# Convolution taps of two of eight heads moved from TensorE to VectorE and ScalarE in a gated delta-rule block

## What was changed

Positions 6 and 7 (heads 3 and 7) are taken out of the folded convolution: TensorE multiplies only by the plain weights (3 matmuls a side instead of 12). ScalarE copies the result into `raw` and writes the newest tap's product into the ring; VectorE adds the three older taps there, two instructions for each tap (one a side); ScalarE then applies SiLU in place (`curve`), and GpSimd squares after that. The visiting order within batches 2 to 7 begins with these two positions; their broadcast tap loads and folded weights go away, and four loads of 128x4 taps come in.

```diff
+APART = (6, 7)
+VISIT = (6, 7, 0, 1, 2, 3, 4, 5, 8)
 # order()
+    def apart(t, b, pos):
+        for j in range(TAPS - 2, -1, -1):
+            put(t + 1.6 + 1.0 * (TAPS - 2 - j), "conv", b, (pos, j))
+        put(t + 5.0, "curve", b, pos)
...
-        for pos in range(NSTEP):
-            put(at(pos), "begin", b, pos)
-            put((at(pos) + at(pos + 1)) / 2, "proj", b, pos)
+        for k, pos in enumerate(VISIT):
+            put(at(k), "begin", b, pos)
+            put((at(k) + at(k + 1)) / 2, "proj", b, pos)
+            if pos in APART:
+                apart((at(k) + at(k + 1)) / 2, b, pos)
+                if pos % 2:
+                    put(at(k + 1) + 7.0, "norm2", b, pos // 2)
...
-    project(3, lambda pos: START + 102.0 + 4.0 * pos if pos < 6 else -9.0 + 18.0 * (pos - 6))
+    project(3, lambda k: START + 102.0 + 4.0 * k if k < 6 else -9.0 + 18.0 * (k - 6))
 # ScalarE, proj()
+                if pos in APART:
+                    k = APART.index(pos)
...
+                        nc.scalar.activation(raw[:, k, :, 0:TAPS - 1], raw[:, k, :, BT:BT + TAPS - 1], ACT.Copy
+                                             ).then_inc(old_done, 1)
+                        act.wait_ge(old_done, conv_use[b, pos] + 1 - len(APART))
+                    nc.scalar.activation(raw[:, k, :, TAPS - 1:], proj_bank[n % 2][:, :].rearrange("p (w t) -> p w t", w=2),
+                                         ACT.Copy)
+                    for slot in range(2):
+                        last = nc.scalar.activation(batch_of(b, HEADS[pos])[:, :, slot, :], ps[:, :, slot, :], ACT.Copy,
+                                                    scale=tap_of[:, 2 * k + slot, TAPS - 1:TAPS])
+                    last.then_inc(silu_done, 1)
+                    return
                 nc.scalar.activation(batch_of(b, HEADS[pos]), ps, ACT.Silu, scale=1 / W_SCALE).then_inc(silu_done, 1)
+
+            def curve(b, pos):
+                act.wait_ge(conv_step[APART.index(pos)], NCONV * (b + 1))
+                kept = batch_of(b, HEADS[pos])
+                nc.scalar.activation(kept, kept, ACT.Silu, scale=1 / W_SCALE).then_inc(conv_done, 1)
 # VectorE
+            def conv(b, at):
+                pos, j = at
+                k = APART.index(pos)
+                dve.wait_ge(silu_done, proj_use[b, pos] + 1)
+                for slot in range(2):
+                    n = NCONV * b + 2 * (TAPS - 2 - j) + slot
+                    if j < TAPS - 2:
+                        dve.wait_ge(conv_step[k], n - 1)
+                    kept = batch_of(b, HEADS[pos])[:, :, slot, :]
+                    vec.scalar_tensor_tensor(out=kept, in0=raw[:, k, slot, j:j + BT].rearrange("p (n t) -> p n t", t=C),
+                                             scalar=tap_of[:, 2 * k + slot, j:j + 1], in1=kept,
+                                             op0=ALU.mult, op1=ALU.add).then_inc(conv_step[k], 1)
 # TensorE
             def taps_of(b, pos, slot):
-                for j in range(TAPS):
+                dst = proj_bank[proj_use[b, pos] % 2][:, slot * BT:(slot + 1) * BT]
+                js = range(TAPS - 1, TAPS) if pos in APART else range(TAPS)
+                for j in js:
                     for n, (w_part, x_part) in enumerate(PARTS):
...
```

More of the change, by code:

```diff
@@ L62 @@
 NSTEP = len(HEADS) + 1
+APART = (6, 7)
+VISIT = (6, 7, 0, 1, 2, 3, 4, 5, 8)
+WHOLE = tuple(pos for pos in range(NSTEP) if pos not in APART)
 LN_EXP = "natural_log_exp_and_others"
@@ L68 @@
     "proj": {"act": 1.6, "pool": 2.6},
+    "curve": {"pool": 0.8},
     "logs": {"dve": 1.0, "act": 1.5},
@@ L103, in put @@
         out.append((t, name, s, i))
+    def apart(t, b, pos):
+        for j in range(TAPS - 2, -1, -1):
+            put(t + 1.6 + 1.0 * (TAPS - 2 - j), "conv", b, (pos, j))
+        put(t + 5.0, "curve", b, pos)
     def project(b, at):
-        for pos in range(NSTEP):
-            put(at(pos), "begin", b, pos)
-            put((at(pos) + at(pos + 1)) / 2, "proj", b, pos)
-            if pos % 2:
-                put(at(pos + 1) + 2.5, "norm2", b, pos // 2)
+        for k, pos in enumerate(VISIT):
[5 more added lines that the diff above has]
+                    put(at(k + 1) + 7.0, "norm2", b, pos // 2)
+            elif pos % 2:
+                put(at(k + 1) + 2.5, "norm2", b, pos // 2)
         put(at(NSTEP) - 0.5, "logs", b, 0)
@@ L115, in steady @@
     def steady(t, span):
-        return lambda pos: t + span * pos / NSTEP
+        cost = [0.0]
+        for pos in VISIT:
+            cost.append(cost[-1] + (0.5 if pos in APART else 1.0))
+        return lambda k: t + span * cost[k] / cost[-1]
     def relate(t, s, j):
@@ L140, in finish @@
             put(t + at * scale, name, s, j)
+    first = START + 8.0
     for p in range(NSTEP // 2):
@@ L144, in order @@
             for k in range(2):
[L145 to L148, removed]
+                pos = 2 * p + k
+                if pos in APART:
+                    t = first + 40.8 + 1.4 * (2 * b + k)
+                    put(t, "begin", b, pos)
+                    put(t + 0.7, "proj", b, pos)
+                    apart(t + 0.7 + 2.4 * b, b, pos)
+                else:
+                    t = first + 3.4 * (4 * p + 2 * b + k)
+                    put(t, "begin", b, pos)
+                    put(t + 1.6, "proj", b, pos)
+            put(START + 57.5 + 5.0 * b if pos in APART else t + 6.5, "norm2", b, p)
     for b in range(2):
@@ L236, in post_ln_block @@
     on_pe = program(steps, "pe")
-    ring_use, proj_use, pair_use, logs_before = {}, {}, {}, {}
+    ring_use, proj_use, conv_use, pair_use, logs_before = {}, {}, {}, {}, {}
     for st in on_pe:
@@ L242, in post_ln_block @@
             proj_use[s, i] = len(proj_use)
+            if i in APART:
+                conv_use[s, i] = len(conv_use)
         elif name == "norm2":
             pair_use[s, i] = len(pair_use)
-            logs_before[s, i] = s if s >= 2 else 0
+            logs_before[s, i] = s if s >= 2 or i == max(APART) // 2 else 0
         if name in ("gate", "vals", "decay", "scores", "cross1", "cross2", "keys", "turn_o", "mix", "split",
@@ L273, in post_ln_block @@
         later = sb("later", [P, C])
-        w_taps = sb("w_taps", [P, NP, 2, TAPS, P], F16)
+        w_taps = sb("w_taps", [P, 2 * len(WHOLE), 2, TAPS, P], F16)
+        w_plain = sb("w_plain", [P, 2 * len(APART), 2, P], F16)
+        tap_of = sb("tap_of", [P, 2 * len(APART), TAPS])
+        raw = sb("raw", [P, len(APART), 2, TAPS - 1 + BT])
         wg16 = sb("wg16", [P, 2, HV], F16)
@@ L379, in post_ln_block @@
         silu_done, sq_done, n2_done = sem("silu_done"), sem("sq_done"), sem("n2_done")
+        conv_step = [sem(f"conv_step{k}") for k in range(len(APART))]
+        conv_done, old_done = sem("conv_done"), sem("old_done")
         ring_done = sem("ring_done")
@@ L407, in post_ln_block @@
         NCONST = 12
-        N_SMALL, N_W, N_MLP = 12, 3, 3
+        N_SMALL, N_W, N_MLP = 12 + 2 * len(APART), 3, 3
+        NCONV = 2 * (TAPS - 1)
         def side(hh):
@@ L420, in chunk_heads, with weight, kind @@
             return ap[:, c * HH:(c + 1) * HH]
+        def weight(pos, slot, part):
+            if pos in APART:
+                return w_plain[:, 2 * APART.index(pos) + slot, part, :]
+            return w_taps[:, 2 * WHOLE.index(pos) + slot, part, :, :].rearrange("p j c -> p (j c)")
+        def kind(pos, slot):
+            return 1 - slot if HEADS[pos] < HH else slot
         def batch_of(b, h):
@@ L469, in _ @@
             sp.dma_start(wo[:, :, :], Wo.rearrange("(a p) n -> p a n", p=P)).then_inc(ld_small, 16)
+            for k, pos in enumerate(APART):
+                for slot in range(2):
+                    conv = (conv_k, conv_q)[kind(pos, slot)]
+                    sp.dma_start(tap_of[:, 2 * k + slot, :], conv[HEADS[pos] * P:(HEADS[pos] + 1) * P, :]
+                                 ).then_inc(ld_small, 16)
             for n, s_n in enumerate((s0, s1, s2)):
@@ L477, in _ @@
             for pos, h in enumerate(HEADS):
+                if pos in APART:
+                    continue
                 for w, conv in enumerate((conv_k, conv_q)):
@@ L548, in _ @@
             nc.gpsimd.memset(ones[:, :], 1.0)
+            nc.gpsimd.memset(raw[:, :, :, 0:TAPS - 1], 0.0)
             nc.gpsimd.memset(eps[:, :], EPS)
@@ L603, in squares @@
                     return
-                pool.wait_ge(silu_done, proj_use[b, pos] + 1)
+                if pos in APART:
+                    pool.wait_ge(conv_done, conv_use[b, pos] + 1)
+                else:
+                    pool.wait_ge(silu_done, proj_use[b, pos] + 1)
                 if pair_use[b, pos // 2] > 0:
@@ L643, in _ @@
             for name, s, i in program(steps, "pool"):
-                if name == "proj":
+                if name == "curve":
                     squares(s, i)
+                elif name == "proj":
+                    if i not in APART:
+                        squares(s, i)
                     if s == 0 and i >= 1:
```

(56 more changed lines are left out.)

## What the kernel has to compute

```python
def _causal_dw_conv_silu(x, w):          # w: channels x 4 taps
    C = x.shape[-1]
    y = jax.lax.conv_general_dilated(jnp.swapaxes(x, 1, 2), w[:, None, :], window_strides=(1,),
                                     padding=[(KS - 1, 0)], feature_group_count=C)
    return jax.nn.silu(jnp.swapaxes(y, 1, 2))

q = _causal_dw_conv_silu(x @ Wq, conv_q).reshape(bsz, seq_len, H, KD)
k = _causal_dw_conv_silu(x @ Wk, conv_k).reshape(bsz, seq_len, H, KD)
v = _causal_dw_conv_silu(x @ Wv, conv_v).reshape(bsz, seq_len, H, VD)
q, k = _l2norm(q), _l2norm(k)
...
def step(state, inp):                    # a scan over the tokens
    retained = jnp.einsum('bhvk,bhk->bhv', state, k_t)
    ...
    state = a4 * (state - b4 * rk) + b4 * vk
    o_t = jnp.einsum('bhvk,bhk->bhv', state, q_t)
```

## The kernel as it stood

| what | before |
|---|---|
| time, median of 3 runs | 665.53 us |
| the profiled execution: its time, its span | 667.77 us, 666.0 us |
| mean granted TensorE clock | 0.944 |
| PE busy | 598.7 us (90%) |
| DVE busy | 348.7 us (52%) |
| ACT busy | 305.8 us (46%) |
| POOL busy | 151.3 us (23%) |
| the chain that ended last | PE 66%, DVE 16%, issue 9% |

### One profiled run, no edit

One profiled execution on the slowest core, in us unless ns is written; L12 is line 12 of the kernel. 1 busy time (PEld: TensorE's weight loads), 2 busy tenths in 40 slices (PEclk: granted clock), 3 DMA queues, 4 the chain that ended last, 5 costly groups with the idle time before them and its releaser, 6 DMA issues.

```text
span 666.0 us, 21542 instructions
## 1 busy us (share of the span) xinstructions
PE 598.7 (90%) x9350; PEld 510.1 (77%) x9350; DVE 348.7 (52%) x885; ACT 305.8 (46%) x533; POOL 151.3 (23%) x169
## 2 busy tenths in 40 slices
PE   4669999996999998999999997999989799999997
PEld 3558877885787887878788886787778587788886
DVE  0784504494254669644445687435447956435442
ACT  3343258331246644664566545555544225345343
POOL 1055735232222221113213220141221001001000
PEclk8699999998697999899899998998989979999999
DMA  5820001102000110210000102100001020000000
GB/s 176 224 65 1 3 1 18 49 2 57 10 14 10 21 39 10 52 24 2 19 11 14 45 10 44 31 2 19 10 10 49 10 57 19 10 2 10 10 10 6
DMA packets 49039, 19.58 MB, mean 29 GB/s; under 512 B 38064, under 2 KB 45488, under 8 KB 48944
## 3 DMA queue, kind: packets, MB, share of 16 engines
q1 hardware_dynamic: 48944, 18.20, 11.6%
HBM read 12.94 MB, written 5.24 MB: 27 GB/s over the span
## 4 chain that ended last, share of the span: by engine, by line
PE 66%; DVE 16%; issue 9%; ACT 3%; DMA 3%; POOL 2%; SPq 2%; DVEq 0%; POOLq 0%
PE bank L1185 18%; PE bank L1210 8%; PE bank L1375 5%; PE recur_ps L1323 5%; DVE prod L977 4%; PE bank L1220 4%; DVE unit L980 3%; PE bank L1255 3%; PE recur_ps L1311 2%; PE bank L1282 2%; PE bank L1246 2%; PE bank L1256 2%; PE recur_ps L1333 2%; PE recur_ps L1292 2%; PE recur_ps L1300 2%
## 5 line engine op out<-in xcount | busy, mean ns | idle before, releaser
L1185 PE MATMUL bank<-x,w_taps 128*128 128x256 f16 x1728 | 219.0, 282 | 9.0 <-DVE w_taps L892 5.9
L1185 PEld LDWEIGHTS bank<-x,w_taps 128*128 128x128 f16 x1728 | 165.9, 100 | 42.5 <-issue 11.1
L608 POOL TENSOR_TENSOR sq<-kq 128x512 f32<-128x512 f32 x64 | 69.0, 1078 | 284.5 <-ACT kq L707 267.0
L707 ACT ACTIVATE kq<-bank 128x512 f32<-128x512 f32 x64 | 38.2, 597 | 78.6 <-PE bank L1185 78.4
L1210 PE MATMUL bank<-x,w_taps 128*128 128x256 f16 x576 | 73.9, 275 | 0.0
L1210 PEld LDWEIGHTS bank<-x,w_taps 128*128 128x128 f16 x576 | 52.8, 98 | 7.8
L980 DVE TENSOR_TENSOR unit<-unit,prod 128x30 f32<-128x30 f32 (+14 forms) x120 | 46.6, 389 | 4.1
L999 DVE TENSOR_TENSOR keyd<-bank,dend 128x512 f32<-128x512 f32 x32 | 22.1, 690 | 44.0 <-PE bank L1282 43.8
L977 DVE TENSOR_TENSOR prod<-unit 128x30 f32<-128x30 f32 (+14 forms) x120 | 42.6, 355 | 2.1
L638 POOL TENSOR_TENSOR state_g<-state,decay_end 128x256 f32<-128x256 f32 x32 | 20.4, 637 | 101.6 <-DVE state L1028 101.6
L1100 DVE SCALAR_TENSOR_TENSOR h<-bank,h 128x512 f16<-128x512 f32 x32 | 22.0, 687 | 38.8 <-ACT h L801 33.4
(11 more groups left out here) (150 smaller groups left out, 943.3 us busy)
## 6 DMA issues: line engine op xcount, KB each, us to landing
kq<-in_L_attn_conv_k SPq DMA_DIRECT2D x8, 256.0 KB, 8.7
kq<-in_L_attn_conv_q SPq DMA_DIRECT2D x8, 256.0 KB, 9.2
scratch<-nmat SPq DMA_DIRECT2D x64, 32.0 KB, 1.7
unit<-scratch SPq DMA_DIRECT2D x4, 512.0 KB, 3.4
scratch<-unit SPq DMA_DIRECT2D x16, 128.0 KB, 2.2
umat<-scratch SPq DMA_DIRECT2D x64, 32.0 KB, 2.0
nmat<-in_L_attn_x SPq DMA_DIRECT2D x4, 256.0 KB, 3.5
xres<-in_L_attn_x SPq DMA_DIRECT2D x16, 64.0 KB, 1.9
```

The costliest lines, as they stand in the source:

```text
L608: nc.gpsimd.tensor_tensor(sq[:, pos % 2, :].rearrange("p (n t) -> p n t", t=2 * C), src, src, ALU.mult).then_inc(sq_done, 1)
L707: nc.scalar.activation(batch_of(b, HEADS[pos]), ps, ACT.Silu, scale=1 / W_SCALE).then_inc(silu_done, 1)
L1185: last = mm(proj_bank[proj_use[b, pos] % 2][:, slot * BT:(slot + 1) * BT], w_taps[:, 2 * pos + slot, w_part, j, :], x16[:, x_part, b * BT ...
```

## Measured

Run time went up by 2.5%.

The changed kernel takes 685.12 us (median of four runs, 681.34 to 685.47) against 666.87 us for the kernel before beside it: ratio of the mean times 1.0252, 95% interval 1.0192 to 1.0311. It is slower by about 17 us (13 to 21 by the interval), where 18 us of gain were forecast.

What follows compares the result with a forecast made beforehand. TensorE was taken to bound the kernel where batches 4 to 7 are projected. Saved: 18 (batches 4 to 7) + 13 (batches 0 to 2) - 5 (opening) - 4 (first inversion) - 4 (steady waits) = 18 us, giving 647 us, range 633 to 661.

Steps and rivals of the forecast that it cites:

- TensorE as the bound, and 31 us saved on the path: Projection: TensorE, busy 38.61 of 40 us, bounds batches 4 to 7; removed matmuls save 18 us there, 13 in batches 0 to 2.
- the 13 us of the opening: Batches 0 to 2: the matmuls removed from TensorE save 13 us, before some 5 us are taken off.
- the 18 us of the steady part: Batches 4 to 7: the matmuls removed from TensorE save 18 us, before 4 us of waits are taken off.
- Batch 3's saving is lost beside the first inversion, and its additions lengthen it by 4 us: Group 0's inversion: batch 3's 4.5 us saving is lost; its twelve additions, 5 us, partly fill gaps and cost 4 us.
- the 4.5 us: Batch 3, projected beside group 0's inversion: the TensorE time its removed matmuls save, taken as lost.
- The opening gives back about 5 us of its 13: Opening: the moved pair's norm waits for ScalarE writes, additions, activation and squares, shrinking the 13 us by some 5 us.
- 4 us for waits in the steady part: Steady part: VectorE waits for ScalarE's three writes, about 1.4 us, before the first addition; 4 us in all.
- its way to the other side: Additions (40 us) and waits hold up the state chain, half clock comes oftener: 675 us; slower by over 1% had 0.05.
- twelve late heads-and-batches: The places where the 96 additions and their waits were said to hold up the state chain, ending at 675 us.
- An addition's price: VectorE's tap additions: 0.42 us each, from the nearest profile row of that shape; twelve of them 5 us, 96 40 us.

## Review

### Why the prediction was wrong

**The main cause.** The change is slower because of VectorE's 96 tap additions. Without them, all else in place, the kernel took 665.67 us (0.996 of before); with them 685.12 us (1.025). With the same 96 instructions on 8 columns instead of 256, order and waits kept, it took 669.8 us (0.995): it is VectorE's time, 48.7 us busy instead of 23.7, that costs about 20 us, not the number of the instructions or the handing over. Nothing pays for it, because taking the 288 matmuls off TensorE was worth between nothing (1.0035, in the old visiting order) and 17 us (in the new one, which itself costs 10 us).

**TensorE as the bound, and 31 us saved on the path: wrong, and the largest error.** The forecast read 38.61 of 40 us busy as "TensorE bounds" and took the full 118 to 130 ns of every matmul removed in batches 0 to 2 (13 us) and 4 to 7 (18 us). With the matmuls left out of the kernel before, its order untouched, it took 672.32 us (1.0035), which refutes this. By the moments of the state updates, the opening, up to the first of them, got 2.1 us shorter instead of 13 (173.81 to 171.76 us), and from there to chunk 16, the stretch of batches 4 to 7, nothing was saved (260.0 us before, 262.6 us then). In the new order the opening gave 1.3 us (174.40 to 173.08 us), and the stretch to chunk 16 gave 13.4 us (268.3 to 254.9 us). So the 13 us of the opening were missing either way, and the 18 us of the steady part hung on the order.

Two things took the gain back in the old order. Busy time at half the granted clock is nearly twice as long for the same work (twelve matmuls in 2.67 us instead of 1.42), and the half clock's share grew from 75 to 137 us of the span, so only 14 of the 34 us left TensorE's busy time; 19 us of new gaps outweighed them. Nor was TensorE the pace-maker everywhere: in the stretch of group 1's inversion the two state updates of chunks 5 and 6 stand 18.6 us apart before, 18.6 us with the matmuls removed in the old order, and 18.4 us in the changed kernel. Whether the lower clock is only a consequence of the new gaps or makes some of them was not separated; no run holds the clock fixed.

The Trainium skill, "TensorE: Matmul & The Clock Gate", section "Part 1: The HAM clock gate", says that the clock has two levels and falls back to the lower one after TensorE has been idle. The changed kernel's trace agrees at one place, in its timeline: ScalarE (L770) waits over 5 us for the additions and TensorE behind it, and then TensorE needs 5.30 us for 24 matmuls, at a granted clock of 0.50 from 79.5 to 85.0 us.

```profile
73.83 12.13 DVE L1026 SCALAR_TENSOR_TENSOR kq<-raw,tap_of,kq 128x256 f32<-128x256 f32 x24
77.95 0.21 ACT L770 ACTIVATE raw<-raw 128x6 f32<-128x6 f32 x1 [5.02 <-DVE kq L1026]
...
79.58 5.30 PE L1284 MATMUL bank<-x,w_taps 128*128 128x256 f16 x24 [5.48 <-ACT kq L776]
```

The same 24 matmuls in the kernel with the removal and no new steps, at a granted clock of 1.00:

```profile
73.57 2.81 PE L1286 MATMUL bank<-x,w_taps 128*128 128x256 f16 x24
```

**Batch 3's saving is lost beside the first inversion, and its additions lengthen it by 4 us: right, within 1 us.** From its first product to its last the inversion of group 0 took 32.1 us in the changed kernel and 29.0 us in the same kernel without the additions. The wait of TensorE for the first transposed blocks behind it went from 5.4 us before to 8.9 us when the matmuls were removed in the new order and 9.9 us in the old one, so most of the 4.5 us became waiting.

**The opening gives back about 5 us of its 13: the 5 about right, the 13 not there.** With the additions the first state update of the changed kernel came 6.9 us later than without them (179.70 against 172.82 us); 3 us are the inversion, and 4 us are left for the forecast 5. The reason was only half seen. VectorE makes weights and gates until 73.8 us and can't add before. `raw` has one buffer a head, so ScalarE can't copy batch 1 before batch 0's additions are over, and TensorE waits 5.48 us for the bank behind it. By the timelines, the sixth of the eight `norm2` steps of batches 0 and 1 began at 71.9 us in the changed kernel and at 74.8 us before, 3 us ahead; the seventh at 84.8 against 81.2 us and the eighth at 95.0 against 87.6 us, 7 us behind.

**4 us for waits in the steady part: the wrong item and too small.** The forecast gave the 4 us to VectorE's waiting for ScalarE's extra writes. ScalarE's new steps without the additions cost 3 us in all (0.9907 to 0.9958), and with additions of 8 columns VectorE waited 16.4 us for them and nothing was lost. The additions' own time in VectorE's queue in batches 4 to 7 was not priced at all: between the changed kernel and the same kernel without them, it took the delay from 6.9 us at the first state update to 16.9 us at chunk 16. The forecast had it only in its way to the other side, as a hold-up of the state chain by the 96 additions, at 675 us; the "twelve late heads-and-batches" named there are eight, two heads in each of batches 4 to 7.

**An addition's price: 0.42 us taken, 0.56 us measured.** The row it was taken from has the same shape, but other operands and another place. In the changed kernel 68 of the 96 additions have no GpSimd instruction beside them and took 0.478 us in the mean, 0.487 us at most; all 11 over 0.7 us (0.83 to 1.27 us) overlap one. The Trainium skill, "VectorE: DVE Perf Modes", section "The TRN2 errata", says that an instruction that reads SBUF pays a fixed latency beside what its columns take. The runs agree in kind: with 32 times fewer columns the median addition still took 0.222 us instead of 0.478.

### What to carry to other kernels

A TensorE that is busy for 96% of a stretch has not been shown to be its bound: where the engines work in a fixed order and the granted clock can fall (0.944 to 0.898 here), try the removal alone in the old order before building what is to replace it. Here that run would have shown 1.0035 where 31 us were hoped for. Work that is moved to VectorE is paid for in its queue, in front of the recurrence and the inversion, even where its share of busy time is 52%; and in such a schedule a removal, an order and a new step have to be measured together, because their effects don't add: the removal was worth nothing in one order and 17 us in the other, and 23.7 us of additions cost nothing where 48.7 us cost 20.

### What the runs showed of the hardware

- With 288 matmuls taken out and nothing else changed, the mean granted clock was lower: 0.888 to 0.916 in ten executions, against 0.933 to 0.953 in 13 of the kernel before beside them. The changed kernel had 0.915 to 0.927.
- A `scalar_tensor_tensor` on 128x256 in SBUF took 0.470 us at the least, 0.478 in the median and up to 1.27 us; on 128x8 it took 0.222 us in the median and 0.297 us in the mean.
- VectorE and GpSimd slowed each other. An addition of 0.478 us took up to 1.27 us when a GpSimd instruction had begun 0.2 to 0.3 us before it, and beside a row of back-to-back additions one GpSimd square of 128x512, else 1.07 us, took 7.15 us.
